# Two adds of the vector part side by side, and the last pair of tiles left out, in the summing pass of a graph network

## The diff under test

The second add of the vector part moves ahead of the product of the gathered vectors with the weights, so that it directly follows the first add, whose result it waits for. In the last round the last pair of tiles (830 and 831) is skipped by GpSimd, VectorE, ScalarE and TensorE; an assertion on the tile count is added. SyncE still loads the records of all tiles.

```diff
@@ TILES
+    assert (E + NT * P) // P <= TILES - 2
@@ stage_sums
+        def n_last(m):
+            return m == DUOS - 1
@@ gpsimd body
                         for h in range(2):
+                            if last and n_last(2 * c_ + h):
+                                continue
                             pool.wait_ge(msg_ready.sem, msg_ready.of(n * 2 + (h - YSLOTS // 2)))
@@ scalar later / body
                     if m < DUOS:
-                        step(i, m)
+                        if not (last and n_last(m)):
+                            step(i, m)
...
                         for q in range(CH):
+                            if last and c_ * CH + q == ROUND - 1:
+                                continue
                             keep(i * ROUND + (c_ * CH + q), at[q], to[q])
@@ vector messages
                     nc.vector.tensor_tensor(ev[:, par, :, 0, :], ev[:, par, :, 0, :], ev[:, par, :, 1, :], ALU.add).then_inc(ev2_ready.sem, 1)
-                    nc.vector.tensor_tensor(m_[:, :, 1:4, 1, :], evd, wd[:, :, MUL:P].unsqueeze(2).to_broadcast([P, 2, 3, MUL]), ALU.mult)
                     wait(dve, ev2_ready, n)
                     nc.vector.tensor_tensor(ev[:, par, :, 0, :], ev[:, par, :, 0, :], ev[:, par, :, 2, :], ALU.add).then_inc(ev3_ready.sem, 1)
+                    nc.vector.tensor_tensor(m_[:, :, 1:4, 1, :], evd, wd[:, :, MUL:P].unsqueeze(2).to_broadcast([P, 2, 3, MUL]), ALU.mult)
                     wait(dve, te_ready, n)
@@ vector body
-                            messages(i, 2 * c_ + h)
+                            if not (last and n_last(2 * c_ + h)):
+                                messages(i, 2 * c_ + h)
@@ tensor body
                             m, t = g // 2, i * ROUND + g
+                            if last and n_last(m):
+                                continue
```

## The computation

```python
es, ev = ys[dst], yv[dst]
sh0, sh1 = edge_sh[:, :1], edge_sh[:, 1:]
m0a = wA * es * sh0
m0b = wD * jnp.einsum('eud,ed->eu', ev, sh1) * INV_SQRT3
m1a = wB[:, :, None] * es[:, :, None] * sh1[:, None, :]
m1b = wC[:, :, None] * ev * sh0[:, :, None]
mid_s = jnp.concatenate([m0a, m0b], axis=1)
mid_v = jnp.concatenate([m1a, m1b], axis=1)
ns = jax.ops.segment_sum(mid_s, src, num_segments=N)
nv = jax.ops.segment_sum(mid_v, src, num_segments=N)
```

## The kernel as it stood

| | |
|---|---|
| median of 3 runs | 3221.66 us (3218.78 to 3232.57) |
| profiled execution, its own time | 3230.76 us |
| its span | 3228.8 us |
| second pass, first gather to last VectorE operation | 1337.2 to 2488.4 us |
| busy in the 50 us from 2300 to 2350 us | PE 45.70, PEld 40.56, DVE 45.69, ACT 39.38, POOL 38.42 us |
| granted TensorE clock in that stretch | 1.00 of full speed |

### Profiler output for the unedited kernel

The page is one execution under the profiler, slowest core; times in us unless marked ns, Lnnn a source line. Parts: engine busy times, 40 slices in busy tenths (PEclk is TensorE's granted clock), DMA queues, the critical chain, the costliest instruction groups (busy, mean ns, idle before and its releaser), DMA issues. The chain is left out here.

```text
span 3228.8 us, 71008 instructions
## 1 busy us (share of the span) xinstructions
PE 2784.0 (86%) x16618; PEld 2137.1 (66%) x16619; DVE 2229.6 (69%) x7314; ACT 1874.5 (58%) x4562; POOL 2009.4 (62%) x1957
## 2 busy tenths in 40 slices
PE   1997999999999999689888888899897954999997
PEld 0885555665555555588777777788776953665664
DVE  3897777777777777488888888889896663223222
ACT  6785555555555555377777777677775342222222
POOL 4564777777777777577777777777774225223222
PEclk9998899999999999899999999999999555999998
DMA  7643333333333333466666665566667152122210
GB/s 191 241 161 103 130 126 129 125 128 126 127 127 126 127 122 127 136 194 199 199 193 196 193 194 188 184 198 200 198 200 140 59 165 92 57 61 96 76 61 9
DMA packets 238288, 460.58 MB, mean 143 GB/s; under 512 B 53014, under 2 KB 152874, under 8 KB 237976
## 3 DMA queue, kind: packets, MB, share of 16 engines
q0 software_dynamic: 88240, 239.90, 23.0%
q1 hardware_dynamic: 148390, 219.08, 21.3%
q10 hardware_dynamic: 1600, 0.92, 0.1%
HBM read 291.03 MB, written 175.44 MB: 144 GB/s over the span
## 5 line engine op out<-in xcount | busy, mean ns | idle before, releaser
L1049 POOL DMA_INDIRECT s_y<-ysctab,s_w x832 | 881.0, 1059 | 266.2 <-issue 234.7
L1173 PE MATMUL s_pO<-s_eq,s_msg 128*128 128x128 f32 x6656 | 919.8, 282 | 120.2 <-DVE s_msg L1143 94.1
L1173 PEld LDWEIGHTS s_pO<-s_eq,s_msg 128*128 128x128 f32 x6656 | 871.3, 195 | 213.1 <-issue 189.2
L785 POOL DMA_INDIRECT rec<-e_rec,e_place x784 | 756.6, 965 | 265.4 <-issue 199.2
L1094 ACT COPY sums<-s_pO x832 | 483.2, 581 | 288.3 <-PE s_pO L1173 280.4
L1133 DVE TENSOR_TENSOR s_ev<-s_y,s_w 128x384 f32<-128x384 f32 x416 | 229.0, 551 | 163.1 <-DMA s_y<-ysctab,s_w 138.2
L1168 PE MATMUL s_pO<-s_zero_b 128*128 128x512 bf16 x832 | 320.9, 386 | 19.2 <-ACT sums L1094 10.5
L950 PE MATMUL e_pW<-e_fc,e_h 64*128 64x256 f32 x1568 | 299.4, 461 | 2.9 <-DVE e_rec L879 2.6
L878 DVE TENSOR_SCALAR e_rec<-e_pW,e_shb 128x128 f32<-128x128 f32 x392 | 136.0, 347 | 229.9 <-PE e_pW L950 228.8
L1075 ACT ACTIVATE s_eq<-iota,s_w 128x128 f32<-128x128 f32 x832 | 288.2, 397 | 10.7 <-DMA s_w<-rec 10.7
L2069 PE MATMUL x_pH<-x_xT,x_w 128*128 128x489 f32 (+1 forms) x512 | 221.5, 592 | 19.3 <-ACT x_hid L1973 18.4
(11 more groups left out here) (300 smaller groups left out, 4909.1 us busy)
## 6 DMA issues: line engine op xcount, KB each, us to landing
s_w<-rec SPq DMA_DIRECT2D x208, 528.0 KB
s_y<-ysctab,s_w POOLq DMA_INDIRECT x832
ysctab<-n_ysc SPq DMA_DIRECT2D x49, 256.0 KB, 2.1
rec<-e_rec,e_place POOLq DMA_INDIRECT x784
buf<-e_zeros SPq DMA_DIRECT2D x48, 172.0 KB
x_w<-in_L_ffn_w SPq DMA_DIRECT2D x16, 512.0 KB, 5.2
x_w<-in_L_ffn_w SPq DMA_DIRECT2D x8, 1024.0 KB, 7.3
x_xb<-buf SPq DMA_DIRECT2D x8, 952.0 KB
```

Of the source, the lines that this page charges most:

```text
L785: pool.indirect_dma_start(k.rec, bass.IndirectOffsetOnAxis(ap=place[:, j, g:g + 1], axis=0), rec[:, j, g, :], None).then_inc(sent[j].sem, 16)
L1049: pool.indirect_dma_start(y[:, s_, :], None, k.ytab, bass.IndirectOffsetOnAxis(ap=w[:, c_, q, D + 1:D + 2].bitcast(I32), axis=0)).then_inc ...
L1173: add = nc.tensor.matmul(pO[:, bass.ds(at[q] + a * P, P)], msg[:, m % 4, g % 2, 2 * a:2 * a + 2, :].rearrange("p b u -> p (b u)"), eq[:, m ...
```

## On the chip

The edit saved 2.4% of the run time.

The kernel with the change takes 3154.71 us (median of 10 runs, 3152.72 to 3159.59). The kernel before, run beside it, takes 3232.33 us (3218.78 to 3253.43). The ratio is 0.9761, with a 95% interval of 0.9738 to 0.9785: faster by 2.4%, where no change was forecast. The ratios in this text are estimates from all the runs of both kernels; they can differ from the quotient of the two medians by 0.001. The profiled execution of the changed kernel has a span of 3157.0 us against 3228.8 us.

What follows compares the result with a forecast made beforehand. The prediction took GpSimd's gathers to bound the second pass at 2.76 us a pair, with VectorE's stalls absorbed. It summed 3221.7 - 2.8 (last pair) + 2 (stalls not absorbed) = 3221 us, between 3209 and 3235.

Steps and rivals of the forecast that it cites:

- What set the pace: Second pass: GpSimd's gathers, 881.0 us of work and 266.2 us of gaps, fill the stage at 2.76 us a pair.
- GpSimd's 2.76 us a pair: Second pass: VectorE's pair, 2.46 us with the stall, stays below GpSimd's 2.76 us.
- The size of the stall: VectorE's second add starts 0.31 us after the first, not 0.20: 0.11 us a pair, making the pair 2.46 us.
- The slack: Second pass: VectorE's 163.1 us of idle time can take 46 us of stalls, with 2 us allowed for loss.
- a loss where VectorE works off a backlog: Second pass: GpSimd waits for slots, half of 46 us comes through, 3242 us; slower by over 0.5% had chance 0.13.
- The last pair: End of the second pass: leaving out the last pair takes about 2.8 us off the path.

## Looking back

### Why the prediction was wrong

**The main cause.** The second pass is paced by GpSimd's gathers, and how long a gather takes depends on how it falls against VectorE's operations. Undisturbed it takes 0.95 us; in the kernel before the mean was 1.059 us, and after the change 0.963. The reordering adds a stall of 0.11 to 0.12 us to VectorE's work on a pair of tiles. That stretches the pair from 2.35 us to just under the 2.50 us of two undisturbed gathers with their gaps of 0.30 us, and the two engines lock in a phase in which 91% of the gathers take under 1.00 us, where 41% did before. Eight gathers of the kernel before were starved (3.92 to 4.59 us, until VectorE paused), which is about 26 us of the gain; after the change none is. GpSimd's busy time fell by 81.4 us and the pass by 80.0 us. With the reordering alone the kernel took 3157.06 us against 3229.03, a ratio of 0.9785. One wait moved to make the same stall in another place, with no operation moved, gave 0.9784 in one place and 0.981 in another. A pair of 2.59 us, with two stalls, gave 0.9892, and one of 2.15 us, with an add left out, gave 1.0023.

**What set the pace: right.** The forecast put the pass on GpSimd, at 2.76 us a pair. Before and after the change the gathers and their gaps fill the pass, and the gain is the gathers' own.

**The step that failed: GpSimd's 2.76 us a pair taken as fixed, whatever VectorE does.** The sum compared VectorE's new 2.46 us with GpSimd's 2.76 us and found that the stall would be absorbed. But 0.19 us of the 2.76 were delay that hung on VectorE's own timing, two gathers at 1.059 instead of 0.963 us. The sum had no term for one engine's effect on the length of the other's instructions. The trace of the kernel before had a sign of it: the gather's mean of 1059 ns beside shortest ones of 0.94 us, for work that is the same each time. A mean well above the minimum, on the engine that sets the pace, should have been asked about before anything was called absorbed.

**The size of the stall: right.** The second add was expected to start 0.31 us after the first; it starts 0.32 us after it. VectorE's pair was expected at 2.46 us; where no gather holds it, it is mostly 2.46 to 2.48 us, and in the lock 2.50.

**The slack: the direction was wrong.** The 163.1 us in which VectorE stood idle were read as room for 46 us of stalls, with 2 us lost. VectorE did more waiting inside its pair, and its idle time before the pair fell to 41.1 us, because rows came sooner. The forecast of a loss where VectorE works off a backlog, up to 3242 us, did not come about either.

**The last pair: right within what can be seen.** It was put at 2.8 us. Left out alone, it gave a ratio of 1.0004 (0.9979 to 1.0028). The full change and the reordering alone differ by 2.35 us, which fits but is inside the spread.

**What stays open.** That VectorE's operations delay the gathers, and gathers VectorE's, is shown by the rows; through what they meet is not. Nor is it known why some gathers starve while others at the same phase take 0.95 us, or how long a pair between 2.35 and 2.46 us would do. The Trainium skill, SBUF — State Buffer, section "Who interferes with whom", states that a VectorE instruction with two SBUF inputs contends with a GpSimd instruction that reads SBUF, the second input coming through a shared read interface. All seven operations of the pair have two SBUF inputs, and the gathers take their row numbers from an SBUF tile, so the trace agrees with it; no run here took one of the inputs away. The same section infers that `tensor_tensor` leaves descriptor generation alone. Here gathers beside a VectorE that ran nothing but `tensor_tensor` took from 0.94 up to 4.59 us, so for this gather, which reads its row numbers from SBUF, the measurement goes the other way. The lone figure of 0.82 us between VectorE's stop and the end of a starved gather is close to a whole gather of 0.95; whether the gather began its work only then wasn't tried.

### What to carry to other kernels

Where GpSimd sets the pace and VectorE works beside it without a break, compare the mean of GpSimd's instruction with its minimum. Here the difference was time that VectorE's timing took, and it was not fixed. Making VectorE faster need not help (six operations in place of seven: 1.0023), and slowing it so that one step of it just fits a whole number of GpSimd's undisturbed steps can be worth more (0.9785). The window was narrow: of the lengths tried, a pair of 2.35 us gave nothing, one of 2.47 the whole, and one of 2.59 half. So measure two or three lengths and redo it whenever either engine's work changes.

### What the runs showed of the hardware that was not expected

- A gather of 128 rows of 256 floats on GpSimd takes 0.94 to 0.95 us where VectorE stands still and at some phases of VectorE's `tensor_tensor` operations, and mostly 1.03 or 1.17 us at others.
- A gather can be starved. Thirteen of them in three kernels (the one before, the last pair left out, the second add left out) took 3.92 to 4.59 us. While each waited, 9 to 11 VectorE operations started without a break, and each ended 0.82 or 0.83 us after VectorE stopped. In the four kernels with one stall a pair and the one with two there was none.
- Two engines can lock to one pace without either waiting for the other's semaphore. The VectorE operation beside which a gather starts is about 0.03 us longer (278 to 314 ns, or 0.42 to 0.45 us), which brings VectorE's pair to the 2.50 us of two gathers; or every second gather takes 1.04 us, which brings two of them to VectorE's 2.59 us.
